# Two fused transformer blocks on eight cores: four batches in rounds through the retention layers, and attention in two stages

## The diff under test

Both first blocks run first, one after the other, with their sums and inputs of the layers kept for all four batches. Then 16 half layers run as a pipeline of 19 rounds: in a round, batch h is projected, batch h-1 gets its scores and retention, h-2 its norms and output product, h-3 its feed-forward product. The experts of both passes fill six slots of each round.

In the first block, row scores of both batches stand among the experts; column scores come afterwards, without experts. Keys are no longer copied for each head: a head is a group of 32 rows of keys and queries, and an item computes two heads in neighbouring row groups into two banks. In the layers, the four row groups of the scores write four banks one after another; the product with the state is cut into four groups of 32 columns; the bias of the gates is added by GpSimd and not by a product with the identity; GpSimd adds the two halves of the rotation.

```diff
-                def scores(m, r):
-                    if r == 0:
-                        pe.wait_ge(qk_copied.sem, qk_copied.at(it, m + 1))
-                        pe.wait_ge(state_ready.sem, state_ready.at(it, m + 1))
-                    if r >= 2:
-                        pe.wait_ge(att_ready.sem, att_ready.at(it, m * NR + r - 1))
-                    dst = B_bank[b] if r % 2 == 0 else bank[7]
-                    rows = slice(32 * r, 32 * r + 32)
-                    for k in range(2):
-                        last = mm(dst[:, k * T:(k + 1) * T], Kh[rows, (2 * b + k) * P:(2 * b + k + 1) * P],
-                                  Qm[rows, b, k].rearrange("p j t -> p (j t)"), start=True, stop=True)
-                    last.then_inc(att_ps.sem, 1)
+            def scores(m):
+                pe.wait_ge(qk_copied, m + 1)
+                pe.wait_ge(state_ready, m + 1)
+                if m + 1 < HALVES:
+                    pe.wait_ge(qk_read, m + 2)
+                    pe.wait_ge(v1_ready, m + 2)
+                    pe.wait_ge(g_ready, m + 2)
+                for k in range(2):
+                    for r in range(4):
+                        rows = slice(32 * r, 32 * r + 32)
+                        last = mm(bank[r][:, half(k)], KQ[rows, (k + 1) * P:(k + 2) * P], Qm[rows, k].rearrange("p j t -> p (j t)"), start=True, stop=True)
+                        if k:
+                            last.then_inc(att_ps, 1)
...
-                    mm(A_bank[b][:, q * T + P:(q + 1) * T], St[:, b, 4 * q:4 * q + 4].rearrange("p h d -> p (h d)"),
-                       Qh[:, b * P:(b + 1) * P], start=False, stop=True, skip_group_check=True).then_inc(ret_ps.sem, 1)
+                    for r in range(4):
+                        last = mm(bank[0][32 * r:32 * r + 32, q * T + P:(q + 1) * T], St[:, 4 * q + r], KQ[:, 0:P], start=False, stop=True,
+                                  skip_group_check=True)
...
-                    for src in (Gbi, Z):
-                        if src is Z:
-                            pe.wait_ge(z_ready.sem, z_ready.at(it, m + 1))
-                        for j, k in enumerate(tiles(b)):
-                            last = mm(A_bank[b][:, j * P:(j + 1) * P], src[:, k], W["ident"][:, :], start=(src is Gbi and j == 0), stop=(src is Z), skip_group_check=True)
+            def turn_z(m):
+                pe.wait_ge(z_ready, m + 1)
+                transposes(bank[4], [Z[:, k] for k in range(2)]).then_inc(zT_ps, 1)
...
+            def add_bias(m):
+                pool.wait_ge(z_normed, m + 1)
+                G.tensor_tensor(Z[:, :], Z[:, :], Gbi[:, m % 3], ALU.add).then_inc(z_ready, 1)
...
-                def columns(n, dst):
-                    b, h = divmod(n, H0)
-                    for j in range(2):
-                        k0 = b * T + (1 - j) * P
-                        mm(dst[:, j * T:(j + 1) * T], Kr[:, h, k0:k0 + P], Qg[:, h // HG, half(b)],
-                           start=(j == 0), stop=False, skip_group_check=True)
+            def col(piece, p, n):
+                b, g, r0 = n // 8, n % 8 // 2, 2 * (n % 2)
+                vacate(piece)
+                pe.wait_ge(q_shifted, 4 * p + 2 * b + g // 2 + 1)
+                banks = pair_banks(piece)
+                for i in range(2):
+                    for j in range(2):
+                        rows = slice(32 * (r0 + j), 32 * (r0 + j) + 32)
+                        first = b * T + (1 - i) * P
+                        mm(banks[:, j, i * T:(i + 1) * T], Kg[rows, g, first:first + P], Qg[rows, g, half(b)], start=(i == 0), stop=False,
+                           skip_group_check=True)
+                for j in range(2):
+                    last = mm(banks[:, j, P:P + T].rearrange("p (k t) -> p k t", k=2), ident_bf, twice(W["mask_k"]), start=False, stop=True,
+                              skip_group_check=True)
+                last.then_inc(cols_ps, 1)
...
+            def half_layer(h):
+                A, B, C, Dm = (0 <= h - i < HALVES for i in range(4))
+                fill(h, 0)
+                if C:
+                    turn_y(h - 2)
+                if A:
+                    turn(h)
+                if B:
+                    turn_qk(h - 1)
+                    state(h - 1)
+                if Dm:
+                    turn_mid(h - 3)
+                fill(h, 1)
+                if A:
+                    project(h)
+                fill(h, 2)
+                if Dm:
+                    hidden(h - 3)
+                fill(h, 3)
+                if B:
+                    scores(h - 1)
+                if C:
+                    turn_z(h - 2)
+                if Dm:
+                    last_product(h - 3)
+                fill(h, 4)
+                if C:
+                    out_project(h - 2)
+                fill(h, 5)
+                if B:
+                    retain(h - 1)
+
+            for piece in SCORE:
+                run(piece)
+            pe.wait_ge(fold_copied, 1)
+            for h in range(HALVES + 3):
+                half_layer(h)
...
+            act.wait_ge(start_in, 16)
             round_up0(0)
             round_up0(1)
+            act.wait_ge(attn0_in, 32)
+            for piece in SCORE:
+                run(piece)
```

`row` is like `col`, with queries as the weights and keys moving, and VectorE takes its maxima from both banks in one instruction. `SCORE` is the list of pieces of both first blocks, `FILL` that of the experts in each slot. The experts and the list that counts them in the slots:

```diff
+PLAN = [
+    2, 1, 1, 1, 2, 2,
+    1, 1, 1, 1, 1, 1,
+    1, 1, 1, 1, 1, 1,
+    1, 1, 0, 1, 1, 1,
...
+    1, 1, 1, 1, 1, 1,
+    1, 1, 1, 0, 0, 0,
+    1, 0, 0, 0, 0, 0,
+]
```

More of the change, by code:

```diff
@@ L195, in shape_constants, with experts0, experts1, couple @@
     return c
+def experts0(p):
+    order = [("up0", p, 0, 0), ("up0", p, 0, 1)]
+    for e in range(1, E0):
+        order += [("up0", p, e, 0), ("down0", p, e - 1, 0), ("up0", p, e, 1), ("down0", p, e - 1, 1)]
+    return order + [("down0", p, E0 - 1, b) for b in range(NB)]
+def experts1(p):
+    def couple(a, c):
+        return [("gate", p, a, c), ("up", p, a, c + 1)]
+    order = []
+    for pair in range(E1 // 2):
+        if pair == 0:
+            order += couple(0, 0) + couple(1, 2)
+        order += couple(3 * pair + 2, 6 * pair + 4)
+        for odd in range(2):
+            hidden = couple(3 * pair + 3 + odd, 6 * pair + 6 + 2 * odd)
+            order += [hidden[0], ("down", p, 2 * pair + odd, 0), hidden[1], ("down", p, 2 * pair + odd, 1)]
+    return order + [("down", p, E1, b) for b in range(NB)]
@@ new lines, with down_blocks, among, opening @@
+C1 = 3 * (E1 // 2) + 2
+def down_blocks(e):
+    pair, odd = (e // 2, e % 2)
+    a = 3 * pair + odd
+    b = 3 * pair + 2 if e < E1 else C1 - 1
+    return [(a, 2 * e), (b, 2 * e + 1)]
+def among(order, extra):
+    out = []
+    for i, piece in enumerate(order):
+        out += [piece] + extra.get(i, [])
+    return out
+def opening(p, first_proj, first_row, rest):
+    extra = {i: list(pieces) for i, pieces in rest.items()}
+    def put(i, *pieces):
+        extra.setdefault(i, []).extend(pieces)
+    for j in range(8):
+        put(first_proj + j, ("proj", p, j))
+    put(first_proj + 8, ("value", p))
+    for n in range(16):
+        put(first_row + n, ("row", p, n))
+        if n % 4 == 3:
+            put(first_row + n, ("maxima", p, n // 8, n % 8 // 4))
+        if n >= 5 and n % 4 == 1:
+            put(first_row + n, ("turnmax", p, n // 8 if n % 8 == 5 else n // 8 - 1, (n - 5) // 4 % 2))
+    return among(experts0(p), extra) + [("turnmax", p, 1, 1)]
@@ new lines, in attention, with closing, head @@
+def attention(p, extra):
+    order = []
+    for n in range(16):
+        order += [("col", p, n)]
+        if n >= 3 and n % 2 == 1:
+            order += [("pv", p, (n - 3) // 2)]
+        order += extra.get(n, [])
+    return order
+def closing(p, b):
+    return [("sums", p, b), ("spread", p, b, 0), ("spread", p, b, 1), ("wo0", p, b)]
+def head(p):
+    return [("stats0", p), ("norm0", p), ("turn0", p), ("logits0", p)]
+SCORE = head(0) + opening(0, 6, 15, {1: [("weights0", 0)]})
+SCORE += attention(0, {
+    1: [("stats0", 1)], 3: [("norm0", 1)], 5: [("turn0", 1)], 7: [("logits0", 1)], 9: [("weights0", 1)], 10: [("sums", 0, 0)],
+    12: [("spread", 0, 0, 0)], 13: [("spread", 0, 0, 1)], 14: [("wo0", 0, 0), ("in1", 0)], 15: [("in2", 0)],
+})
@@ new lines, in fills, with banks_in_turn @@
+def fills():
+    queue = experts1(0) + experts1(1)
+    out = {}
+    for i, n in enumerate(PLAN):
+        h, s = divmod(i, SLOTS)
+        out[h, s] = LAST.get((h, s), []) + queue[:n]
+        queue = queue[n:]
+    assert not queue
+    return out
+FILL = fills()
+def banks_in_turn():
+    where = {}
+    turn, lane = 0, 0
+    order = SCORE + [piece for h in range(HALVES + 3) for s in range(SLOTS) for piece in FILL[h, s]]
+    weighed = [i for i, piece in enumerate(order) if piece[0] == "pv"]
+    spans = [(weighed[0], weighed[7]), (weighed[8], len(order))]
+    for i, piece in enumerate(order):
+        kind = piece[0]
+        if kind in ("row", "col"):
+            where[piece] = [2 * turn, 2 * turn + 1]
+            turn = 1 - turn
+        elif kind == "proj":
+            where[piece] = [piece[2] % 4]
```

(299 more changed lines are left out.)

1861 lines of the change are left out of this document (665 added, 1196 removed), and 18 rows, old and new, of tables (PLAN_LAST, PLAN_NEXT).

## The program it belongs to

```python
x = L0_attn_x                      # 32 batches, 256 tokens, 128 wide, float32
xn = _layernorm(x)
x = x + attention(xn) + experts0(xn)          # first block
xn = _layernorm(x)
x = x + retention_layers(xn) + experts1(xn)   # second block

# attention: 16 heads of 8, causal, scores = q k / sqrt(8) - slope * distance, softmax over keys
# experts0: logits of 12, the two largest; 8 experts of 128 -> 256 -> 128 with silu, 4 that pass x through
# retention_layers: 4 times
Yr = _retention(_layer_norm(X), Wq[i], Wk[i], Wv[i], Wg[i], Wo[i]) + X
X = gelu(_layer_norm(Yr) @ W1[i]) @ W2[i] + Yr
# _retention: 8 heads of 16, rotated q and k, att = (Q K) * decay, Y = att V, norm of each head, swish gate, Wo
# experts1: the two largest of 8 experts and one shared; silu(g) * u, 192 wide
```

## The kernel as it stood

| | |
|---|---|
| measured time, median of 3 | 566.11 us (564.5 to 567.22) |
| span of the profiled execution, slowest core | 565.5 us |
| TensorE busy, matmul | 478.4 us (85%), 3200 records |
| VectorE busy | 308.2 us (55%) |
| ScalarE busy | 230.8 us (41%) |
| GpSimd busy | 162.3 us (29%) |
| chain that ended last: TensorE / VectorE / ScalarE / GpSimd | 62% / 18% / 9% / 4% |
| mean granted TensorE clock, slowest core | 0.927 |
| first score products on the chain in the half layers at 451.35 us and at 536.50 us, four half layers apart | 21.3 us for each |

### One profiled run, no edit

One profiled execution on the slowest core, in us unless ns is written; L12 is line 12 of the kernel. 1 busy time (PEld: TensorE's weight loads), 2 busy tenths in 40 slices (PEclk: granted clock), 3 DMA queues, 4 the chain that ended last, 5 costly groups with the idle time before them and its releaser, 6 DMA issues.

```text
span 565.5 us, 8426 instructions; the slowest of 8 cores (557.0 to 565.5 us)
## 1 busy us (share of the span) xinstructions
PE 478.4 (85%) x3200; PEld 359.0 (63%) x3200; DVE 308.2 (55%) x872; ACT 230.8 (41%) x435; POOL 162.3 (29%) x197
## 2 busy tenths in 40 slices
PE   2699889779997888989797987978888889889895
PEld 2586656557865576777575665665665657657664
DVE  3247822556674464765545693265545547566554
ACT  2338254214424434354346424531433424443532
POOL 5109610132332131321234411013232223223231
PEclk9999999768999999898798999995968979997999
DMA  8960000000000000000000000000000000000000
GB/s 211 333 230 1 1 1 1 2 1 1 1 1 1 1 1 1 2 0 1 1 1 1 19 1 2 1 1 1 1 0 1 1 1 1 2 1 2 0 1 19
DMA packets 3735, 11.97 MB, mean 21 GB/s; under 512 B 240, under 2 KB 2544, under 8 KB 3440
## 3 DMA queue, kind: packets, MB, share of 16 engines
q1 hardware_dynamic: 3696, 11.45, 6.5%
HBM read 10.92 MB, written 0.52 MB: 20 GB/s over the span
## 4 chain that ended last, share of the span: by engine, by line
PE 62%; DVE 18%; ACT 9%; POOL 4%; issue 4%; DMA 2%; SPq 1%; DVEq 0%; POOLq 0%
PE bank L604 14%; PE bank L914 7%; PE bank L871 5%; PE bank L595 4%; PE bank L927 3%; PE bank L596 3%; PE bank L597 3%; DVE xh L1486 3%; DVE Pr L1723 3%; PE bank L965 3%; PE bank L930 2%; POOL ln_r L1359 2%; DVE st L1477 2%; DMA s_ffn<-w_ffn 2%; PE bank L724 2%
## 5 line engine op out<-in xcount | busy, mean ns | idle before, releaser
L604 PE MATMUL bank<-s_ffn,hf 128*128 128x128 f32 x544 | 77.1, 288 | 6.5 <-DVE x L1556 3.0
L604 PEld LDWEIGHTS bank<-s_ffn,hf 128*128 128x128 f32 x544 | 72.4, 201 | 15.2 <-issue 9.9
L1356 POOL TENSOR_TENSOR ln_v<-mv,s_start 128x2 f32<-128x2 f32 x36 | 7.1, 196 | 258.6 <-DVE mv L1481 258.6
L1420 POOL TENSOR_TENSOR rr<-rv,s_start 128x8 f32<-128x8 f32 x32 | 51.8, 1636 | 55.6 <-DVE rv L1734 55.6
L914 PE MATMUL bank<-Km 32*128 32x256 f32 x256 | 59.1, 422 | 4.7 <-DVE Pr L1723 1.6
L1723 DVE TENSOR_TENSOR Pr<-bank,s_attn 128x512 f32<-128x512 f32 x64 | 42.2, 681 | 35.2 <-PE bank L914 35.2
L1184 ACT ACTIVATE Km<-bank,s_attn 128x256 f32<-128x256 f32 x32 | 18.1, 564 | 81.5 <-PE bank L591 81.5
L914 PEld LDWEIGHTS bank<-Km 32*128 32x128 f32 x256 | 35.1, 195 | 15.8 <-DVE Pr L1723 4.5
L1162 ACT ACTIVATE Pr<-bank 128x384 f32<-128x384 f32 x64 | 28.6, 496 | 37.7 <-PE bank L807 37.7
L871 PE MATMUL bank<-s_attn,Km 128*128 128x256 f32 x128 | 35.5, 426 | 5.9 <-ACT Km L1184 5.9
L604 PE MATMUL bank<-s_attn,Km 128*128 128x128 f32 x192 | 31.6, 305 | 6.0 <-ACT Km L1245 6.0
(11 more groups left out here) (162 smaller groups left out, 1016.3 us busy)
## 6 DMA issues: line engine op xcount, KB each, us to landing
s_attn<-w_attn SPq DMA_DIRECT2D x1, 3402.0 KB, 22.2
s_ffn<-w_ffn SPq DMA_DIRECT2D x1, 2944.0 KB, 31.2
s_ffn<-w_ffn SPq DMA_DIRECT2D x2, 768.0 KB, 10.5
s_attn<-w_attn SPq DMA_DIRECT2D x1, 583.5 KB, 9.9
s_late<-w_late SPq DMA_DIRECT2D x1, 528.0 KB, 23.3
x_in<-x SPq DMA_DIRECT2D x2, 256.0 KB, 10.0
s_ffn<-w_ffn SPq DMA_DIRECT2D x2, 256.0 KB, 6.5
out<-X SPq DMA_DIRECT2D x2, 256.0 KB, 2.3
```

The source lines that it names most:

```text
L604: last = mm(dst[:, col + i * P:col + (i + 1) * P], lhs[j][:, k * P:(k + 1) * P], rhs_blocks[j], start=(j == 0), stop=(j == n - 1))
L1420: G.tensor_tensor(rr[:, b, heads], rv[:, b, heads], W["minus_half"][:, 0:H1], ALU.pow).then_inc(var_root.sem, 1)
```

## Forecast, written ahead of the run

TensorE was taken to bound the kernel where the change acts. From 566 us, 70 us of cheaper products and 8 us of idle time were subtracted and 10 us of losses added: 498 us, between 472 and 530 us.

## Timing with the edit

The kernel now needs 23.7% less time.

The changed kernel takes 434.88 us in the median of four runs (428.92 to 472.93) against 565.31 us (564.04 to 567.22). The ratio is 0.763, 95% interval 0.757 to 0.769: 24% faster, where 12% was forecast. The run of 472.93 us was a slow one, in which the four cores of one die were granted a clock of 0.83 to 0.89, and ratios go by runs without such a die. Beside the experiments the changed kernel took 429.5 us against 566.9 us, ratio 0.758 (0.750 to 0.766).

A forecast was written before the change was run, and what follows sets the result against it.

The forecast's parts named there:

- 70 us for cheaper products: TensorE's products other than the experts: summed savings of 60 to 79 us, taken as 70 us.
- the scores of the layers: Second block, 59.1 us busy: four row groups side by side save 22 us, or 41 us if all overlap.
- the state: Product with the state, 17.8 us on TensorE: cut into four column groups, about 9 us less.
- the bias: Bias of the gates leaves TensorE: half of 17.4 us goes, 9 us.
- column scores: Column score products, 28.1 us on TensorE: become pairs of row groups and should halve, 14 us less.
- row scores: Row score products, 21.7 us on TensorE: 16 paired items in place of 24 in each pass, 6 us less.
- should shrink a little: TensorE's idle time, 87 us of the span: four independent batches take 8 us off.
- the granted clock might fall further: Clock, 0.85 in a late second-block window: may fall with a busier TensorE; part of a 10 us allowance for losses.
- The strongest way to the other side: Rounds: in-order engines with many hand-overs keep 21 us each, 399 us for 19 rounds, 589 us in all; slower given 0.10.
- The 10 us given back: Allowance against the savings: columns without experts, pipeline drain over three rounds, start waiting for attention weights, lower clock; 10 us.

## Review

### Why the prediction was wrong

Forecast were 498 us with a range of 472 to 530 us; measured were 434.9 us. The direction was right, the size was not.

**The product work was sized well, in part by luck.** The prediction gave 70 us for cheaper products: score products of four row groups side by side, a product with the state in column groups, a bias moved off TensorE, and column and row scores in pairs of row groups. Work at full clock fell by 68.2 us (441.0 to 372.8 us). The terms missed in both directions: the scores of the layers gave 41 us (59.1 to 18.3), the upper end of 22 to 41; the state gave 5 us in place of 9, the bias 10 in place of 9, column scores 9 in place of 14 (12 on a core that ran them at the full clock), row scores 5 in place of 6: 70 us in busy time. That the saving in the scores of the layers lay on the path is shown: with these scores issued in their old grouping the changed kernel took 37 us more, 466.6 us (31 to 33 us more on the median cores), and their busy time was 51.9 us. The Trainium skill states in TensorEngine Tiling (Array Packing), Key Properties, that tiles in different parts of the array work in parallel. The trace agrees: sixteen records over four row groups take 1.15 us, where four in one row group took 1.05 us. The other terms of the 70 us were not taken back one by one.

**The step that failed is the idle time.** The prediction said that TensorE's idle time "should shrink a little", by 8 of 87 us. It fell by 51 us, to 35.9 us. The prediction named the four batches, but gave no reason for that size and did not list what ended the waits. The largest were hand-overs inside one batch's chain: 17.1 us for the normed input of a layer, 6.4 for the rotated queries and keys, 6.0 for the gelu, 5.9 for the projection's input, together 35 us, and after the change each of them is under 3 us. Of the 51 us, 40 went in the layers and 11 in the start and the first blocks, outside the rounds of four batches; there the wait for the attention's probabilities alone went from 6.3 to 0.1 us. In the kernel before, a half layer has products of at most two batches and of the experts to put between; in the changed one a round has four stages of four batches, whose inputs mostly lie ready. That is the main cause of what the prediction missed. That the changed kernel depends on it is shown by taking it away: with the same products in the same four stages, but two batches at a time, idle time was 116.7 us and the time 545 to 551 us, 115 to 121 us more than the changed kernel. That variant is not the kernel before, though: its largest wait is for another hand-over, the root of the heads' variances and the bias on GpSimd (43.5 us, against 1.1 us before the change). What ties the cause to the kernel before is that 0.7 us of latency added to 36 layer norms, 25 us in all, cost it 23 us and the changed kernel 12 us: that hand-over lay open before, and half of the added latency is covered now.

**The clock went the other way.** The prediction gave time back, among other things since the granted clock might fall further with a busier TensorE. It rose: in the last 237.6 us, the rounds, it was 0.97, where the second blocks had 0.91 and 0.89, and its price on the slowest core went from 37.4 to 23.9 us (on the others it was 25 to 35 us and is 7 to 12 us). It went with the waits, not against them: with two batches at a time and the same products, idle time tripled and the cores' mean granted clocks were 0.908 to 0.941 instead of 0.939 to 0.979; with slower layer norms the kernel before had 0.909 to 0.931 instead of 0.927 to 0.950, with no product added. The Trainium skill states in TensorE: Matmul & The Clock Gate, The HAM clock gate, that the default state is throttled and that activity releases the throttle. By that rule fewer waits give clock back, and these runs agree, but for one stretch of 27 us on a TensorE without waits, which stands in the last section.

**The strongest way to the other side did not come.** It had in-order engines with many hand-overs keep the 21 us of a half layer in each of 19 rounds, 589 us in all. A round takes 12.6 us. The limit of a round is TensorE's work: it is busy 221.7 of 237.6 us, and the slower grouping of the scores is paid in full. But the hand-overs are close behind: of 1.4 us of latency added to each round, by the slower layer norm, 0.6 us show in its length (13.1 us). So a round has some 0.8 us to spare for hand-overs, an estimate from these two numbers, and no more.

**The 10 us given back** for columns without experts, the drain, the start and the clock can't be checked term by term. TensorE idles 20 us of the 195 us up to the first round, 7.7 us of them in the wait for the first input, and 16 us of the rest; the clock, one of these terms, gave time back and took none.

The sum: 68 us of work, 51 us of idle time and 13.5 us of clock are the 133 us between the two profiled spans (71, 51 and 10 us by the smaller estimate of the clock's price). The prediction had 70, 8 and, for the clock with the other losses, -10.

What stays open: how much of the 40 us of idle time in the layers went because of four batches and how much by the new order inside a stage (the addition of the rotated halves and of the bias on GpSimd, six slots for experts in place of twelve) was not separated in the kernel before.

### What to carry to other kernels

Split the span into work at full clock, the price of the clock and idle time before sizing a new schedule, and size each. For idle time, list what ends the waits: if they are hand-overs inside one chain, a pipeline whose stages belong to independent pieces of data can remove most of them, as it did here, where the granted clock rose as well. Then ask how much latency a round can still cover; here it was under 1 us. Score products over 32 rows are worth issuing with all four row groups side by side into four banks: against the old order, with other products between the groups, this gave 31 to 37 us here.

### What the hardware showed that was not expected

Low clock came with a TensorE that was never idle. In the stage of column scores of the first pass on the slowest core of the profiled execution, TensorE was busy 19.98 of 20 us and the granted clock was 0.58, after row and column scores over 32 rows had begun (us, length, busy times, clock):

```profile
40.00:60.00 20.00, 20.00 (x150) 14.84 (x148) 17.21 (x36) 3.59 (x6) 0.00 (x0) 1.00 0.00 1
60.00:80.00 20.00, 19.01 (x140) 11.42 (x142) 10.35 (x31) 9.19 (x12) 1.82 (x4) 0.73 0.01 1
80.00:100.00 20.00, 19.98 (x137) 11.05 (x138) 7.03 (x32) 7.78 (x11) 0.00 (x0) 0.58 0.01 1
```

On this core it stood at 1.2 GHz from 69.4 to 96.7 us; six of the seven others have no such stretch there (one has 86.0 to 92.8 us), and the core's span was 432.6 us where the median core's was 421 us. It is no single event. The profiled executions of the changed kernel beside the experiments, of the one with the old grouping of scores and of the one with the slower layer norm had it too, on one core each (70.5 to 97.8, 70.1 to 97.4 and 69.5 to 96.8 us), and each time this was the slowest core, 9 to 12 us behind the median: it is part of the measured time. So busy time in the trace alone does not tell which clock is granted. Why it fell on one core and not on the others is not known.
